# Four slab buffers in place of two in a graph-attention kernel

**Profile.** One profiled execution on the slowest core, in us unless ns is written; L12 is line 12 of the kernel. 1 busy time (PEld: TensorE's weight loads), 2 busy tenths in 40 slices (PEclk: granted clock), 3 DMA queues, 4 the chain that ended last, 5 costly groups with the idle time before them and its releaser, 6 DMA issues.

```text
span 2718.7 us, 31649 instructions
## 1 busy us (share of the span) xinstructions
PE 2147.6 (79%) x8542; PEld 1466.4 (54%) x8542; DVE 2045.1 (75%) x5740; ACT 1254.9 (46%) x1684; POOL 118.6 (4%) x171
## 2 busy tenths in 40 slices
PE   2759985899898989236897999595999999998755
PEld 1537764677676767123345556263565566566344
DVE  2387788787887878851588788888887888788873
ACT  3435442555445555004345665362555655654331
POOL 1010000000000000000000000000000000000001
PEclk9979997999999999668998999797999999999877
DMA  5344443344444441002220211111112111211100
GB/s 127 115 106 99 102 92 88 86 104 97 98 104 116 116 115 50 10 2 95 85 79 1 70 38 46 46 36 45 35 41 64 40 48 52 70 31 39 38 16 20
DMA packets 94430, 180.97 MB, mean 67 GB/s; under 512 B 8832, under 2 KB 54336, under 8 KB 94272
## 3 DMA queue, kind: packets, MB, share of 16 engines
q1 hardware_dynamic: 86784, 135.07, 16.5%
q0 software_dynamic: 7488, 44.31, 8.4%
HBM read 158.89 MB, written 20.45 MB: 66 GB/s over the span
## 4 chain that ended last, share of the span: by engine, by line
PE 48%; DVE 26%; ACT 9%; issue 9%; DVEq 4%; DMA 2%; SPq 0%; POOL 0%; ACTq 0%; POOLq 0%
PE ax L453 20%; PE sg L526 11%; DVE e L1147 5%; PE tr L433 5%; DVE w L996 3%; ACT e L625 3%; DVE found L1000 3%; PE lg L463 3%; DVE w L852 2%; PE op L498 2%; ACT pt L589 2%; ACT e L652 2%; PE op L506 1%; PE lg L464 1%; DVEq L777 1%
## 5 line engine op out<-in xcount | busy, mean ns | idle before, releaser
L526 PE MATMUL sg<-feat,slab 128*128 128x257 f32 (+1 forms) x2704 | 896.4, 488 | 44.5 <-DMA slab<-in_adjt 44.5
L526 PEld LDWEIGHTS sg<-feat,slab 128*128 128x128 f32 x2704 | 507.6, 190 | 420.8 <-issue 320.6
L670 ACT ACTIVATE junk<-e,minus_t 128x3327 bf16<-128x3327 f32 x144 | 442.2, 3071 | 265.2 <-DVE minus_t L845 217.7
L589 ACT ACTIVATE pt<-tr 128x512 f32<-128x512 f32 (+1 forms) x442 | 239.2, 558 | 667.1 <-PE tr L433 664.5
L433 PE MATMUL tr<-ident,e 128*128 128x128 f32 x1352 | 210.8, 284 | 259.2 <-DVEq L1165 171.5
L453 PE MATMUL ax<-xa,pt 128*128 128x256 f32 x1352 | 335.6, 395 | 86.6 <-ACT pt L589 86.6
L433 PEld LDWEIGHTS tr<-ident,e 128*128 128x128 f32 x1352 | 174.8, 147 | 301.3 <-DVEq L1165 129.1
L453 PE MATMUL ax<-feat,pt 128*128 128x256 f32 x1352 | 329.4, 389 | 6.3 <-ACT pt L589 6.3
L453 PEld LDWEIGHTS ax<-xa,pt 128*128 128x128 f32 x1352 | 254.8, 198 | 123.4 <-ACT pt L589 53.7
L852 DVE SCALAR_TENSOR_TENSOR w<-e,tx 128x3327 f32<-128x3327 f32 x84 | 309.6, 3686 | 7.6 <-issue 0.5
L453 PEld LDWEIGHTS ax<-feat,pt 128*128 128x128 f32 x1352 | 249.9, 194 | 42.4 <-ACT pt L589 8.4
(11 more groups left out here) (249 smaller groups left out, 1811.3 us busy)
## 6 DMA issues: line engine op xcount, KB each, us to landing
slab<-in_adjt SPq DMA_DIRECT2D x104, 448.0 KB, 3.4
xa<-in_adjt POOLq DMA_DIRECT2D x52, 832.0 KB, 8.7
slab<-in_adjt SPq DMA_DIRECT2D x104, 384.0 KB, 3.2
part_dram<-part SPq DMA_DIRECT2D x26, 256.0 KB, 4.0
part<-part_dram SPq DMA_DIRECT2D x26, 256.0 KB, 3.9
xa<-in_x SPq DMA_DIRECT2D x1, 3328.0 KB, 15.7
qh<-q_hi SPq DMA_DIRECT2D x52, 64.0 KB, 2.4
ql<-q_lo SPq DMA_DIRECT2D x52, 64.0 KB, 2.6
```

What stands on the lines that cost most here:

```text
L526: last = pe.matmul(dst, slab[p % 2][:, b, :], rhs, start=j == 0, stop=step == 0 and j == NT - 1)
L589: act.activation(pt[i][:, 0:blocks * P], tr[i][:, 0:blocks * P], ACT.Copy).then_inc(tr_copied, 1)
L670: act.activation(junk[:, 0:N], es[a][:, 0:N], fn, bias=minus_t[:, a:a + 1], accum_out=into[:, a:a + 1]).then_inc(probed, 1)
```

**Starting point.**

| | before |
|---|---|
| median of 3 executions | 2721.86 us (2718.79 to 2722.99) |
| profiled execution, its own time | 2721.55 us |
| its span in the trace | 2718.7 us |
| TensorE (PE) busy | 2147.6 us, 79% |
| VectorE (DVE) busy | 2045.1 us, 75% |
| ScalarE (ACT) busy | 1254.9 us, 46% |
| mean granted TensorE clock | 0.926 |

**Task.**

```python
S = S + eye(n)
Rf = S / clip(S.sum(axis=1, keepdims=True), 1e-12)
Rb = S / clip(S.sum(axis=0), 1e-12)[:, None]
Xf, Xb, Xa, Z = X, X, X, 0
for s in range(2):
    A = adj_from_feats(Xa, W1, W2, W3)   # softmax of Xa W1 W2 (Xa W3)^T,
    Xf = Rf @ Xf                         # cut to a nucleus of 0.9, softmax again
    Xb = Rb @ Xb
    Xa = A @ Xa
    Z = Z + (Xf @ U1[s] + Xb @ U2[s] + Xa @ U3[s])
Y = X + Z
return (Y - mean(Y)) / sqrt(var(Y) + 1e-5) * gamma + beta   # then x + this
```

**Patch.** Each of the four slabs of a tile gets a buffer and a semaphore of its own. A request for slab `p` now waits for the products that read slab `p` of the tile before, so four requests can be outstanding instead of two. The four slabs of a slot's first tile are requested together, ahead of the stores of that slot, and the four of the second tile behind them. The two added buffers take 7 KB more on each partition; the memory for the descriptors of GpSimd's transfers is set to 1024 bytes.

```diff
-        slab = [sb(f"slab{i}", [P, PART_BLOCKS, P]) for i in range(2)]
+        slab = [sb(f"slab{i}", [P, PART_BLOCKS, P]) for i in range(PARTS)]
...
-        slab_loaded = [sem(f"slab_loaded{i}") for i in range(2)]
+        slab_loaded = [sem(f"slab_loaded{i}") for i in range(PARTS)]
...
-                        wait(sp, slab_used, n - 1)
+                        wait(sp, slab_used, n - PARTS + 1)
                         j, blocks = SLAB[p]
-                        sp.dma_start(slab[p % 2][:, 0:blocks, :],
+                        sp.dma_start(slab[p][:, 0:blocks, :],
                                      adjt[bass.ds(TILES * (g + 1) + a, 1), :, j:j + blocks].rearrange("t p b n -> p (t b) n")
-                                     ).then_inc(slab_loaded[p % 2], 16)
+                                     ).then_inc(slab_loaded[p], 16)
...
-                        load_slab(0, 0)
-                        load_slab(0, 1)
+                        for p in range(PARTS):
+                            load_slab(0, p)
...
                     if begin:
-                        for a in range(TILES):
-                            for p in range(PARTS):
-                                if a or p >= 2:
-                                    load_slab(a, p)
+                        for p in range(PARTS):
+                            load_slab(1, p)
...
-                                pe.wait_ge(slab_loaded[p % 2], 16 * (PARTS // 2 * per_tile(step, g + 1, a) + p // 2 + 1))
+                                pe.wait_ge(slab_loaded[p], 16 * (per_tile(step, g + 1, a) + 1))
...
-                                    last = pe.matmul(dst, slab[p % 2][:, b, :], rhs, start=j == 0, stop=step == 0 and j == NT - 1)
+                                    last = pe.matmul(dst, slab[p][:, b, :], rhs, start=j == 0, stop=step == 0 and j == NT - 1)
...
-    nc = bacc.Bacc("TRN2", target_bir_lowering=False, num_devices=1)
+    nc = bacc.Bacc("TRN2", target_bir_lowering=False, num_devices=1, dynamic_dma_scratch_size=1024)
```

**Outcome.** The edit hardly moved the run time (+0.31%).

The kernel after took 2729.71 us (median of 8 executions, 2728.69 to 2731.05) where the kernel before took 2722.11 us (median of 8, 2718.37 to 2724.54). The ratio is 1.0031 with a 95% interval of [1.0020, 1.0042], so the change made the kernel 0.3% slower. Lines of the kernel after stand two lower: L524 is L526 of before, L431 is L433, L451 is L453, and L1102 is L1104.

The account below looks back on a forecast made before the run. The prediction took VectorE's solve, not the adjacency products beside it, to bound step 0, with slower attends reaching VectorE's wait at L1180. From 2722 us, 12 lost less 6 gained gave about 2728 us, 8 times in 10 between 2713 and 2738.

Parts of the forecast that it names:

- The waits for slabs go, and little of them lies on the path: Step 0's adjacency products: they run beside VectorE's solve, which waited for their end only 4 times, 9.1 us in all.
- The 52 products of a slot need 11.6 us, so 13 to 15 us of idle time open up: Step 0, each of 12 slots: products need 11.6 us but run 27.6 us; about 13 to 15 us of waiting should go.
- Six fast starts and three in between become slow, 17 us, of which 11 to 12 us reach the end: Step 0's attends after idle TensorE: 6 x 2.5 + 3 x 0.9, about 17 us, two thirds reaching the end.
- About 6 us are gained, most of them in the first slot: Step 0, VectorE's waits for the end of the adjacency products: 6 us gained, most of it in the first slot.
- Nothing for the descriptor memory: Column sums, needed only at the end of step 0: the smaller descriptor memory touches them, counted as nothing.
- The rival: VectorE's 2 to 4 us waits on nothing visible, ending 12 solves, shorten; half the slow starts off path; 2711 us; faster 0.24.

**Why the time was forecast rightly, and by which terms not.**

Forecast was 2728 us, slower by 6 us; measured was 2729.7 us, slower by 7.6 us. **The main cause: without the waits for slabs, TensorE finished the adjacency products of step 0 earlier and then idled, its granted clock fell, and the next attend, which is on the path, started at the lower clock.** The twelve starts of step 0 (the first twenty TensorE records of each attend) took 61.0 us in place of 54.0 us, 7.0 us more. With useless products in this idle time the kernel with four buffers took 2716.1 us, 13.6 us less, and the kernel before with its shorter idle time filled likewise took 2716.8 us: then, by the medians, four buffers cost nothing against two. **Nearly as large, and not forecast, was a second cost: VectorE's code came late.** From the flag's reduction to the first instruction behind the branch it took 3.8 to 5.1 us in four slots before and 5.8 to 6.0 us after, and the solves of these slots (from the first adjacency product to the attend) grew by the same 6.5 us in all. With the stores into `part_dram`, and the slabs behind them, moved out of this time the kernel took 2722.7 us, 7.0 us less, with the slow starts unchanged.

Point by point:

- *The waits for slabs go, and little of them lies on the path.* Right. They fell from 44.5 to 2.1 us in TensorE's product group. In step 1 there were none to remove.
- *The 52 products of a slot need 11.6 us, so 13 to 15 us of idle time open up.* Wrong, the step that was mis-sized first. A row of 26 records was read as the 26 products of a tile, but each of these products leaves two records (11 useless products show as 22), so a row of 26 is half a tile. The 104 records need 22.7 us of the 27.6 us, and the waits for slabs in that slot were 3.9 us in all. So the idle time ahead of the twelve attends grew by 3.6 to 6.8 us, 5.0 us on average, in place of 13 to 15 us; outside the slots at 199 and 460 us it was 0.1 to 4.4 us before and is 4.9 to 9.3 us now. The count was there to be read: the rows of that slot, x26, x12, x26, x26 and x14, make 104 records for 52 products. The time given for a tile of step 1, 11.2 us, is half of it for the same reason (two tiles take 45.7 us there).
- *Six fast starts and three in between become slow, 17 us, of which 11 to 12 us reach the end.* The direction was right, and the size too large: 7.0 us. Six fast starts slowed by 1.1 to 2.4 us each, not 2.5 us, and two slow ones became faster by 1.1 us. TensorE's stages grew by the same 7.0 us as the starts, so what was lost reached the start of step 1 whole, and not by two thirds.
- *About 6 us are gained, most of them in the first slot.* Half of that, 3.3 us, and all of it in the first slot: 0.4 us ahead of its first product and 2.9 us in its solve. Of the four waits that were counted as VectorE's for the products' end, 9.1 us, only that one became shorter (3.95 to 1.01 us); the other three kept their 1.7 us. All later slots together gave next to nothing, because there the products had ended 0.1 to 4.4 us ahead of the attend already, or, in the slot at 460 us, 31 us.
- *Nothing for the descriptor memory.* Right that it costs nothing: alone it made no loss, 2720.0 us beside 2723.2 us for the kernel before.
- *The rival: transfers move away from the wait for which the profile shows no releaser, and it shrinks.* It was the right place and the wrong sign: from between 3.8 and 5.1 us the wait grew to between 5.8 and 6.0 us. SyncE requests in program order, and freed from the slab waits it sent two 256 KB stores, the queries and the next slabs straight into the 4 us in which VectorE waits for 8 KB of code; the DMA engines were 86 and 89% busy there in two such slots, against 22 and 32% before. This term, 6.5 us, was missing in the forecast, and it made up for the starts, which were sized 4 to 5 us too large. Together, 7.0 + 6.5 - 3.3 is 10.2 us at the start of step 1; by the end of the profiled executions 8.4 us were left.

So the mechanism that carried the forecast held, but that its time came within 2 us was luck: the starts cost 4 to 5 us less than forecast and step 1 gave 1.7 us back, while the gain was 2.7 us smaller than forecast and 6.5 us of late code were not in the sum.

One thing stays open: with late code still in it, the filled kernel with four buffers should be some 3 us slower than the filled one with two. The profiled executions show 4.0 us (spans of 2716.3 and 2712.3 us), but the medians show none, 2716.1 and 2716.8 us, and the executions of the two kernels lie between 2714.1 and 2719.5 us and between 2713.7 and 2721.8 us. What late code costs once the idle time is filled was not shown.

The Trainium skill, "TensorE: Matmul & The Clock Gate", section "HAM oscillation — how this bites in real kernels", tells of waits that let the clock fall in every round of a loop. The trace agrees: in idle stretches of 5.02 and 9.21 us ahead of attends the granted clock was 0.79 and 0.76 on average, though these waits are for VectorE's weights and not for a transfer. The Trainium skill, "Runtime: NRT & Kernel Launch", section "Instruction fetch mechanics", says that a taken branch to code that isn't at hand stalls until this code is transferred. The trace agrees in what it shows, an 8 KB instruction packet in each of these waits of 3.8 to 6.0 us.

**What to carry to other kernels.**

A wait that is removed off the path leaves idle time somewhere; ask where TensorE will then stand still, and whether the work behind that idle time is on the path, since it may start at the lower clock. A queue that works in program order is also a schedule: when its first requests no longer wait, everything behind them moves earlier, and it is worth asking what small transfer, such as an engine's code, it will then meet. Count the records of one product before multiplying a row's time by the number of products.

**What the runs showed of the hardware that was not expected.**

- Useless products in TensorE's idle time made both kernels faster: 2716.8 us in place of 2723.5 us with two buffers, and 2716.1 us in place of 2729.7 us with four.
- VectorE's code packet started 0.8 us after the reduction with no transfer running (182.67 to 183.45 us, before), 2.3 to 2.6 us after it at a DMA share of 0.70 to 0.79 (stores moved), and 3.9 to 4.1 us after it at 0.86 to 0.89 (after). It does not go by this share alone: in the kernel before it came 3.2 us after the reduction at 0.46, and at the next branch of the same slots, ahead of L792 (after: L790), it came 2.1 to 2.4 us after the reduction at shares of 0.00 to 0.63.
- Idle time did not slow every start alike: in the kernel before, behind 2.45 us the attend at 841 us started fast (3.58 us), and behind 2.53 us the one at 538 us did not (5.09 us).
